# Router ranks of three pairs on GpSimd and TensorE, two clears moved to GpSimd, and all engine orders laid anew

**Trace summary.** The page is one execution under the profiler, slowest core; times in us unless marked ns, Lnnn a source line. Parts: engine busy times, 40 slices in busy tenths (PEclk is TensorE's granted clock), DMA queues, the critical chain, the costliest instruction groups (busy, mean ns, idle before and its releaser), DMA issues.

```text
span 590.5 us, 17157 instructions; the slowest of 8 cores (585.4 to 590.5 us)
## 1 busy us (share of the span) xinstructions
PE 507.1 (86%) x4909; PEld 339.1 (57%) x4909; DVE 498.9 (84%) x2474; ACT 400.2 (68%) x1008; POOL 179.6 (30%) x230
## 2 busy tenths in 40 slices
...
DMA packets 12648, 17.60 MB, mean 30 GB/s; under 512 B 802, under 2 KB 11918, under 8 KB 12428
## 3 DMA queue, kind: packets, MB, share of 16 engines
...
## 4 chain that ended last, share of the span: by engine, by line
PE 33%; DVE 27%; issue 22%; ACT 9%; SPq 3%; DMA 3%; POOL 2%; DVEq 0%; ACTq 0%; POOLq 0%
DVE w_s L2241 13%; DVE m L2236 8%; PE ps_s L1244 7%; PE ps_s L957 4%; SPq L683 3%; PE ps_y L971 2%; DMA hg<-gT 2%; DVE m L2224 2%; PE ps_vx L1151 2%; PE ps_s L832 2%; PE ps_y L860 1%; PE ps_s L841 1%; POOL hp L1735 1%; ACT e L1402 1%; PE ps_u L1137 1%
## 5 line engine op out<-in xcount | busy, mean ns | idle before, releaser
L2241 DVE MATCH_REPLACE8 w_s<-m,w_s 128x188 f32<-128x188 f32 x672 | 219.7, 334 | 0.0
L2236 DVE MAX8 m<-w_s 128x8 f32<-128x188 f32 x576 | 165.9, 337 | 0.3 <-DVE qk0s L1956 0.2
L1244 PE MATMUL ps_s<-still 128*128 128x256 bf16 x835 | 107.1, 282 | 1.6 <-DVE still L1873 1.6
L1735 POOL TENSOR_TENSOR hp<-hr,hg 128x376 f32<-128x376 f32 (+1 forms) x80 | 65.6, 830 | 92.4 <-ACT hr L1439 51.0
L1244 PEld LDWEIGHTS ps_s<-still 128*128 128x128 bf16 x835 | 83.1, 101 | 17.3 <-issue 5.3
L1402 ACT ACTIVATE e<-ps_s 128x992 f32<-128x992 f32 x64 | 62.7, 996 | 3.6 <-PE ps_y L864 2.8
L1740 POOL TENSOR_TENSOR e_s<-e_s,w_s 128x564 f32<-128x564 f32 x31 | 42.7, 1379 | 67.5 <-ACT w_s L1530 67.5
L957 PE MATMUL ps_s<-hn1T,pack_up 128*128 128x376 f32 (+1 forms) x160 | 60.2, 474 | 1.1 <-ACT gT L1430 0.9
L2241 DVE MATCH_VALUE_LOAD w_s<-m,w_s 128x8 f32 x672 | 50.1, 75 | 4.3 <-ACT e_s L1518 4.1
L1538 ACT COPY pt<-ps_u 128x380 f32<-128x380 f32 x64 | 30.1, 470 | 34.5 <-PE ps_u L1139 34.3
L1439 ACT ACTIVATE hr<-ps_s,pack_down 128x376 f32<-128x376 f32 (+1 forms) x80 | 39.0, 510 | 12.8 <-PE ps_s L957 11.0
...
## 6 DMA issues: line engine op xcount, KB each, us to landing
...
```

Of the source, the lines that this page charges most:

```text
L1244: pe.matmul(bank(b)[:, 0:STAND_IN], still[:, 0:P], still[:], start=True, stop=True)
L1735: pool.tensor_tensor(hp[:, e % RING, c], hr[:, e % RING, c], hg[:, q, c], ALU.mult).then_inc(*pool_f.step(f"hp{e}"))
L2236: dve.max(m8[:, k, t, :], w_s[:, k, t, :]).then_inc(*dve_t.step(f"k{k}r{r}m{t}"))
L2241: dve.match_replace(w_s[:, k, t, :], m8[:, k, t, :], w_s[:, k, t, :], NEG)\
```

**Starting point.**

| what | before |
|---|---|
| time, median of 3 runs | 595.05 us (594.55 to 596.25) |
| span of the profiled execution, slowest core | 590.5 us |
| spans of the 8 cores | 585.4 to 590.5 us |
| PE, TensorE matmul, busy | 507.1 us (86%) |
| of it stand-ins on line 1244 | 107.1 us |
| DVE, VectorE, busy | 498.9 us (84%) |
| of it MATCH_REPLACE8 and MAX8 | 219.7 and 165.9 us |
| ACT, ScalarE, busy | 400.2 us (68%) |
| POOL, GpSimd, busy | 179.6 us (30%) |

**Computes.**

```python
def reference(x, ...):            # x: 64 sequences of 375 tokens, 64 channels
    h = tok(x)                    # 4 dense layers with tanh, then a 15-tap convolution, stride 2: 188 tokens
    h = h + attn0(_layernorm(h))  # causal, 32 heads of 2, rms-normed queries and keys
    h = h + moe(_layernorm(h))    # 16 experts, top 2 by a gate, layernorm behind
    h = h + attn1(_layernorm(h))  # 8 heads of 8, below
    h = h + ffn1(_layernorm(h))   # below
    return h

def attn1(x):                     # layernorm on each head's q and k
    attn = jnp.einsum('bhnd,bhmd->bhnm', q, k) * scale
    _, top_idx = jax.lax.top_k(attn, k_val)      # k_val = int(188 * 0.3) = 56 keys of each query
    attn = jax.nn.softmax(attn + mask, axis=-1)  # all others masked
    ...

def ffn1(x):
    weights = (jnp.einsum('bsd,do->bso', x, wr) + br)[..., 0]   # the router
    k = max(1, int(CAPACITY * s))
    kk = k - 1 if k > 1 else 1
    _, idx = jax.lax.top_k(weights, k)
    sel_idx = idx[:, :kk]                        # 93 of 188 tokens go through the layer
    y = (gelu(sel @ w1 + b1) @ w2 + b2) * w_sel[..., None]
    return zeros.at[sel_idx].set(y) + x
```

**Change tried.** The token comparisons of pairs 0 to 2 go to GpSimd as plain comparisons into bfloat16 tiles in the space of the old queries and keys, TensorE sums them by matmuls against a column of ones, ScalarE copies what is spread and the ranks out of PSUM, and GpSimd masks, multiplies and adds. The last pair's stay on VectorE. The rooms `zq` and `zk` are cleared on GpSimd, not on VectorE. TensorE's pieces of scores and weighed values, of up and down projections, and of turned and weighed values become separate pieces of the order. The orders of all four engines, the fills and the stand-ins are new.

```diff
-PE_ATTEND = [x for n in range(18) for x in ([f"sc{n}"] if n < 16 else []) + ([f"pv{n - 2}"] if n >= 2 else [])]
+PE_ATTEND, PE_WEIGHED = [f"sc{n}" for n in range(16)], [f"pv{n}" for n in range(16)]
...
-PE_EXPERTS = [x for e in range(E + 2) for x in ([f"z{e}"] if e < E else []) + ([f"o{e - 3}", f"o{e - 2}"] if e > 2 and e % 2 else [])]
+PE_UPS, PE_DOWNS = [f"z{e}" for e in range(E)], [f"o{e}" for e in range(E)]
...
-VALUE_STEPS = 2 * CHUNKS + 1
-PE_VALUES = [x for k in range(CHUNKS + 1) for x in ([f"pv{k - 1}"] if k else []) + ([f"pt0_{k}", f"pt1_{k}"] if k < CHUNKS else [])]
+PE_TURNED, PE_VALUES = [f"pt{m}_{k}" for k in range(CHUNKS) for m in range(2)], [f"pv{k}" for k in range(CHUNKS)]
...
+POOL_CHOOSE = [f"{what}{n}" for n in range(4) for what in ("less", "same")] + ["before", "kept", "taken", "fed", "out"]
...
 PE_ORDER = """
...
-idle:3.7 val:3.16 idle:3.7 y1T:3 idle:3.3 yn1T:3 idle:3.6 proj1:3 idle:3.36 h3T:3 idle:3.7 route:3 ffz0:3 ffz1:3
-spread:3 ffo:3 ffT:3
...
+idle:3.4 val:3.2 idle:3.5 spread:0 idle:3.12 spread:1 idle:3.16 spread:2 idle:3.18 val:3.3 idle:3.11 vw:3.1 idle:3.4
+val:3.4 idle:3.12 val:3.5 idle:3.11 vw:3.2 idle:3.4 val:3.6 idle:3.52 val:3.7 idle:3.7 vw:3.3 val:3.8 idle:3.7 val:3.9
+idle:3.7 vw:3.4 val:3.10 idle:3.7 val:3.11 idle:3.41 vw:3.5 cn:0 idle:3.4 val:3.12 idle:3.7 val:3.13 idle:3.7 vw:3.6
+idle:3.37 cn:1 idle:3.31 val:3.14 idle:3.7 val:3.15 idle:3.7 vw:3.7 idle:3.12 cn:2 idle:3.1 y1T:3 idle:3.3 yn1T:3
+idle:3.5 proj1:3 idle:3.32 h3T:3 idle:3.7 route:3 ffz0:3 idle:3.4 ffz1:3 idle:3.10 spread:3 idle:2.4 ffo:3 idle:2.6
+ffT:3
...
 POOL_ORDER = """
...
-kept:2.2 hf:4 kept:2.3 gains:3 rests:3.0 rests:3.1 kept:2.4 kept:2.5 order:0 kept:2.6 kept:2.7 kept:3.0 h3:2 kept:3.1
-keep:3 hr:2 kept:3.2 residual:2 kept:3.3 kept:3.4 kept:3.5 kept:3.6
...
+he:4 residual:1 hf:4 kept:2.3 order:0 gains:3 rests:3.0 rests:3.1 kept:2.4 kept:2.5 kept:2.6 kept:2.7 kept:3.0 hr:2
+h3:2 kept:3.1 kept:3.2 residual:2 keep:3 kept:3.3 kept:3.4 kept:3.5 po:0.0 po:0.1 po:0.2 po:0.3 po:0.4 po:0.5 po:0.6
+po:0.7 po:0.8 kept:3.6 po:0.9 po:0.10 po:0.11 po:1.0 po:1.1 po:1.2 po:1.3 po:1.4 po:1.5 po:1.6 po:1.7 po:1.8 po:1.9
+po:1.10 po:1.11 po:2.0 po:2.1 po:2.2 po:2.3 po:2.4 po:2.5 po:2.6 po:2.7 po:2.8 po:2.9 po:2.10 po:2.11
...
 DVE_ORDER = """
...
-max:2.7 mx:4 nh:4 max:3.0 max:3.1 max:3.2 max:3.3 max:3.4 max:3.5 ba:2 bn:2 max:3.6 max:3.7 lk:0 ch:0.0 ch:0.1 ch:0.2
-ch:0.3 ch:0.4 ch:0.5 ch:0.6 ch:0.7 ch:0.8 ch:0.9 ch:0.10 ch:0.11 ch:1.0 ch:1.1 ba:3 ch:1.2 ch:1.3 ch:1.4 ch:1.5 ch:1.6
-ch:1.7 ch:1.8 ch:1.9 bn:3 ch:1.10 ch:1.11 ch:2.0 ch:2.1 ch:2.2 ch:2.3 ch:2.4 ch:2.5 ch:2.6 ch:2.7 ch:2.8 ch:2.9
-ch:2.10 ch:2.11 ch:3.0 ch:3.1 ch:3.2 ch:3.3 ch:3.4 ch:3.5 ch:3.6 ch:3.7 ch:3.8 ch:3.9 ch:3.10 ch:3.11 rest:0
...
+nh:4 max:2.7 max:3.0 max:3.1 max:3.2 max:3.3 ba:2 max:3.4 max:3.5 bn:2 max:3.6 max:3.7 lk:0 ba:3 bn:3 ch:3.0 ch:3.1
+ch:3.2 ch:3.3 ch:3.4 ch:3.5 ch:3.6 ch:3.7 ch:3.8 ch:3.9 ch:3.10 ch:3.11 rest:0
...
+        late_zk = zk[:].rearrange("p h r -> p (h r)").bitcast(F32)[0:TP]
+        late_zq = zq[:].rearrange("p h r -> p (h r)").bitcast(F32)[0:TP]
+        routed = late_zk[:, 0:(PAIRS - 1) * (2 * T + 4)].rearrange("p (i c) -> p i c", i=PAIRS - 1)
+        compared = late_zk[:, (PAIRS - 1) * (2 * T + 4):(PAIRS - 1) * (2 * T + 4) + 2 * T].bitcast(BF16).rearrange("p (n j) -> p n j", n=4)
+        equals = late_zk[:, (PAIRS - 1) * (2 * T + 4) + 2 * T:(PAIRS - 1) * (2 * T + 4) + 3 * T].bitcast(BF16).rearrange("p (n j) -> p n j", n=4)
+        ranked = sb("ranked", [TP, PAIRS - 1, 4])
+        one_b = ones[:].bitcast(BF16)[0:TP, 1:2]
...
-                sp.wait_ge(*dve_c.of("ch11", i))
+                sp.wait_ge(*(dve_c.of("ch11", 0) if i == PAIRS - 1 else pool_c.of("out", i)))
...
-                def step(n):
-                    if n < 16:
-                        scores(n)
-                    if n >= 2:
-                        values(n - 2)
-                return step
+                return scores, values
...
-                def step(e):
-                    if e < E:
-                        up(e)
-                    if e > 2 and e % 2:
-                        for late in (e - 3, e - 2):
-                            pe.wait_ge(*pool_f.of(f"hp{late}", n))
-                        down(e - 3)
-                        down(e - 2)
-                return step
+                def downs(e):
+                    for late in (e, e + 1):
+                        pe.wait_ge(*pool_f.of(f"hp{late}", n))
+                    down(e)
+                    down(e + 1)
+                return up, downs
...
-                if m == 0 and k:
-                    weighed1(i, k - 1)
-                if m == 0 and k < CHUNKS:
+                if m == 0:
...
+            def ranks(i):
+                pe.wait_ge(*pool_c.of("before", i))
+                for n in range(4):
+                    t, u = n // 2, n % 2
+                    parts = [compared[:, m + u, TP * t:TP * t + TP] for m in (0, 2)] + [equals[:, n]]
+                    for m, part_ in enumerate(parts):
+                        last = pe.matmul(bank(i)[0:TP, RANKS_AT + n:RANKS_AT + n + 1], part_, one_b, start=m == 0, stop=m == 2)
+                last.then_inc(*pe_ranked.step("ranks"))
...
+            for z in (zk, zq):
+                pool.memset(z[:].bitcast(F32), 0.0).then_inc(const_pool, 1)
+            pool.wait_ge(const_pool, POOL_CONSTANTS - 1)
+            pool.memset(zk[:, :, 12:15], 1.0).then_inc(const_pool, 1)
...
+            def choose(i, k):
+                weight = routed[:, i, 2 * T:2 * T + 4]
+                if k < 8:
+                    n, same = k // 2, k % 2
+                    if k == 0:
+                        pool.wait_ge(*act_spread.of("spread", i))
+                        pool.wait_ge(*order_known.of("third", 0))
+                        if i:
+                            pool.wait_ge(*pe_ranked.of("ranks", i - 1))
+                    own, others = weight[:, n:n + 1], routed[:, i, T * (n % 2):T * (n % 2) + T]
+                    if same:
+                        c = slice(TP * (n // 2), TP * (n // 2) + TP)
+                        pool.tensor_scalar(equals[:, n], others[:, c], own, None, ALU.is_equal).then_inc(*pool_c.step(f"same{n}"))
+                    else:
+                        if n < 2:
+                            pool.tensor_scalar(compared[:, n, TP:T], others[:, TP:T], own, None, ALU.is_le)
+                        c = slice(0, TP if n < 2 else T)
+                        pool.tensor_scalar(compared[:, n, c], others[:, c], own, None, ALU.is_lt).then_inc(*pool_c.step(f"less{n}"))
+                elif k == 8:
+                    pool.wait_ge(*pool_c.of("same3", i))
+                    pool.tensor_tensor(equals, equals, later[0:TP].unsqueeze(1).broadcast_to([TP, 4, TP]), ALU.mult)\
+                        .then_inc(*pool_c.step("before"))
+                elif k == 9:
+                    pool.wait_ge(*act_ranked.of("ranks", i))
+                    pool.tensor_scalar(ranked[:, i], ranked[:, i], float(CAP), None, ALU.is_lt).then_inc(*pool_c.step("kept"))
+                    pool.wait_ge(*pool_c.of("kept", i))
+                    pool.tensor_tensor(taken[:, i], ranked[:, i], weight, ALU.mult).then_inc(*pool_c.step("taken"))
+                elif k == 10:
+                    pool.wait_ge(*pool_c.of("taken", i))
+                    pool.wait_ge(*act_b.of("ffTc", i))
+                    pool.tensor_tensor(ffy[:, i], ffy[:, i], taken[:, i].unsqueeze(2).broadcast_to([TP, 4, D]), ALU.mult)\
+                        .then_inc(*pool_c.step("fed"))
+                else:
+                    pool.wait_ge(*pool_c.of("fed", i))
+                    pool.wait_ge(*pool_h.of("hsum", i))
+                    pool.tensor_tensor(ffy[:, i], ffy[:, i], hsum[:, i], ALU.add).then_inc(*pool_c.step("out"))
...
-            for z in (zq, zk):
-                const(dve.memset(z[:].bitcast(F32), 0.0))
...
-                if i == PAIRS - 1:
-                    dve.wait_ge(*pe_b.of("ffT", i))
-                else:
-                    dve.wait_ge(*act_b.of("ffTc", i))
-                fed = ps_u[0:TP, 0:256].rearrange("p (n c) -> p n c", n=4) if i == PAIRS - 1 else ffy[:, i]
+                dve.wait_ge(*dve_c.of("ch9", 0))
+                dve.wait_ge(*pe_b.of("ffT", i))
+                fed = ps_u[0:TP, 0:256].rearrange("p (n c) -> p n c", n=4)
...
-            choices = [choose(i) for i in range(PAIRS)]
-            stages = {"frow": first_rows, "lc": later_constants, "max": first_max, "ch": lambda i, _: next(choices[i])}
+            choices = choose(PAIRS - 1)
```

More of the change, by code:

```diff
@@ L34 @@
 LATE_ROOM = P - S1
+RANKS_AT = 400
 H0, HD0 = 32, 2
@@ L228 @@
[L228 to L257, removed]
@@ L258 @@
-val:3.9 idle:3.9 val:3.10 spread:2 val:3.11 idle:3.38 val:3.12 idle:3.8 val:3.13 idle:3.7 val:3.14 idle:3.8 val:3.15
-idle:3.7 val:3.16 idle:3.7 y1T:3 idle:3.3 yn1T:3 idle:3.6 proj1:3 idle:3.36 h3T:3 idle:3.7 route:3 ffz0:3 ffz1:3
-spread:3 ffo:3 ffT:3
```

(53 more changed lines are left out.)

139 lines of the change are left out of this document (79 added, 60 removed), and 12 rows, old and new, of the table FILLS.

**Forecast.** VectorE was taken to bound the kernel from about 129 us to the top-k's end near 561 us. 595.05 less 0.5 (clears), 0.5 (rank comparisons) and 2 (new order) gave 592.0 us, range 585.0 to 599.0.

**Effect.** Run time went up by 0.69%.

The changed kernel takes 598.19 us against 595.05 us, a ratio of 1.0069 (95% interval 1.0054 to 1.0085): 0.7% slower. The ratio is estimated from all 17 runs of each kernel and is not the quotient of the two medians, which would be 1.0053. The profiled execution's span is 594.7 us on its slowest core, against 590.5.

A forecast was written before the change was run, and what follows sets the result against it.

The forecast's parts named there:

- just fit: GpSimd late in the kernel: about 7 us of rank work per pair, 20 us in all, fits gaps of 12.45 and 7.09 us.
- The way to the other side: Before the last pair's closing chain: if GpSimd takes twice 20 us, it starts some 8 us late, 603 us; slower overall 0.25.
- VectorE's rank comparisons do not bind: Behind the last top-k chunk, in gaps of the TensorE-filled closing chain: removing three pairs' comparisons gives at most 1 us.
- The head of VectorE: First 20 us, VectorE busy only 10.49: taking away two clears of 1.8 us gives perhaps 0.5 us.
- The new order: Before 129 us: split TensorE pieces start sooner, first top-k chunk 1 to 4 us earlier, each microsecond kept; 2 us in sum.

**Why the prediction was wrong.**

The change was forecast to take 592.0 us and took 598.19; slower had a chance of 0.25.

The main cause is the place of the rank work in the orders of TensorE and ScalarE. In TensorE's the sums of pair 1's ranks stand ahead of the last chunk's values, those of pair 2 ahead of the last pair's closing chain, and each has to wait until GpSimd has made the comparisons. GpSimd ended pair 2's comparisons at 571.04 us, while VectorE had ended the top-k at 556.85. With those matmuls and their copies moved behind, GpSimd's work unchanged, the kernel took 591.38 us; with the ranks of the three pairs back on VectorE it took 589.47 us.

- **The step that failed: GpSimd's rank work was said to "just fit", so its wait was left out of the sum.** It was priced at about 7 us per pair, 20 in all. It is 8.8 to 8.9 us per pair on GpSimd, some 27 in all, and 10.0 us with the handovers to TensorE and ScalarE: in the changed kernel pair 2's runs from 564.56 to 574.57 us. On all eight cores the sums of pair 2 start 10.13 to 10.17 us behind those of pair 1. The larger mistake is that the three pairs were taken as one block of work that can fill any gap. They are a chain across three engines. Pair 0's comparisons ended at 543.30 us, but TensorE came to their sums at 551.02, behind 41 stand-ins; ScalarE copied them at 551.80, and only behind that did GpSimd finish pair 0 and start pair 1 at 554.41. The 7.7 us from 543.30 to 551.02, less one subtraction of 1.38 us, are lost to GpSimd.
- **The wait had two ends.** ScalarE's copy of pair 1's ranks stands ahead of its exponentials of the last chunk, so VectorE, done with the top-k at 556.85 us, waited 5.59 us for them. ScalarE in the changed kernel:

```profile
551.80 0.16 ACT L1673 COPY ranked<-ps_s 94x4 f32<-94x4 f32 x1 [4.75 <-PE ps_s L1239]
...
561.79 0.16 ACT L1673 COPY ranked<-ps_s 94x4 f32<-94x4 f32 x1 [7.54 <-PE ps_s L1239]
561.87 1.14 ACT L1556 ACTIVATE w_s<-w_s,nmax 128x188 f32<-128x188 f32 x3
```

- **The way to the other side was named, but tied to the wrong condition.** The prediction said that TensorE now waits for the comparisons of the third pair (pair 2) ahead of the closing chain, which would start 8 us late, for 603 us, if GpSimd took twice its 20 us. The chain started that late without twice the work, by the handovers. From the end of the top-k to the start of the closing chain the kernel before took 6.9 us (561.81 to 568.75) and the changed one 15.0 us (556.85 to 571.81), 8.0 us more; as the top-k ended 5.0 us earlier, the time came out at 598 and not 603. On the slowest core TensorE comes to the sums of pair 2 just when GpSimd is ready (571.18 and 571.04 us), so no wait shows there; on four other cores it waits 1.58 to 1.61 us.
- **That VectorE's rank comparisons do not bind was right.** With all of them back on VectorE the kernel took 589.47 us, 8.7 us less than the changed one by the medians and no more than with GpSimd's work placed behind the chain (591.38 us). No run shows a gain from moving them.
- **The head of VectorE was mis-sized.** The clears were priced at 0.5 us, as VectorE was busy only 10.49 of the first 20 us. But the clears stand ahead of the first layer norm in a row of instructions with gaps of at most 0.39 us from 9.61 us on: its sum started at 18.97 us right behind the clears, and starts at 16.86 now. Putting only the clears back on VectorE raised the time by 2.0 us, to 600.22.
- **The new order was mis-sized both ways.** Its first top-k instruction was expected 1 to 4 us earlier and comes 12.2 us earlier (9.9 by the medians of the eight cores; 3.6 of them go when the clears go back to VectorE, and the rest was not separated between the split pieces, the orders and the stand-ins). It was said that each of these is one at the end, as VectorE then runs without gaps. Busy time of PE, PEld, DVE, ACT and POOL from the first to the last top-k instruction, before and then after:

```profile
129.10:561.80 432.70, 369.36 (x3509) 245.45 (x3505) 421.91 (x2169) 301.72 (x794) 145.73 (x164) 0.87 0.10 23
```

```profile
116.90:556.85 439.95, 424.79 (x4213) 295.76 (x4212) 422.94 (x2169) 307.25 (x804) 155.81 (x185) 0.99 0.10 23
```

VectorE runs the same 2169 instructions there, but idles 17.0 and not 10.8 us: 6.2 us of the 12.2 go to new gaps, 1.0 to the same instructions taking longer in sum (421.91 and 422.94 us), and 5.0 arrive. The gaps belong to the new order and not to the rank work, as they are still 17.0 us with the ranks back on VectorE. With the rank work out of the way the 5 us show as 4.8 us in the time (589.47 against 594.22 us of the kernel before in the same runs), or 3.7 us by the ratio.
- **Stand-ins alone were not the loss.** Without the 31 that stand between the sums of pair 1 and the last chunk's values the kernel took 598.27 us, as the wait for pair 2 stayed.
